# A four-block transformer on eight cores: unsplit f32 products, f32 activations in PSUM, and new orders of work

**Profiler page.** The page is one execution under the profiler, slowest core; times in us unless marked ns, Lnnn a source line. Parts: engine busy times, 40 slices in busy tenths (PEclk is TensorE's granted clock), DMA queues, the critical chain, the costliest instruction groups (busy, mean ns, idle before and its releaser), DMA issues.

```text
span 170.0 us, 2538 instructions; the slowest of 8 cores (166.8 to 170.0 us)
## 1 busy us (share of the span) xinstructions
PE 143.7 (85%) x872; PEld 127.1 (75%) x872; DVE 127.3 (75%) x262; ACT 73.6 (43%) x127; POOL 97.5 (57%) x75
## 2 busy tenths in 40 slices
PE   4829999868699599998269999956999999987993
PEld 3627899758496488887169989856988888975893
DVE  1269389949998959898983899997789545768182
ACT  3117477438611546849720856540021223380350
POOL 1428699936745273939950799999898300002330
PEclk9975999999999879999965999997899999999999
DMA  4899999000000003982000000000020000000001
GB/s 101 144 403 181 359 332 237 39 2 0 4 0 0 2 0 120 348 288 114 0 2 4 0 0 0 4 0 0 0 62 0 4 0 0 0 0 2 4 0 62
DMA packets 3324, 11.96 MB, mean 70 GB/s; under 512 B 368, under 2 KB 752, under 8 KB 2800
## 3 DMA queue, kind: packets, MB, share of 16 engines
q1 hardware_dynamic: 3312, 11.81, 23.3%
HBM read 11.54 MB, written 0.26 MB: 69 GB/s over the span
## 4 chain that ended last, share of the span: by engine, by line
PE 52%; DVE 20%; DMA 11%; issue 9%; ACT 4%; POOL 1%; SPq 1%; DVEq 0%; ACTq 0%
PE ps L911 33%; PE ps L1096 7%; DMA wo_raw<-in_wo 6%; DMA x<-in_x 5%; PE ps L927 4%; PE ps L1080 3%; DVE xn L365 2%; PE ps L1181 2%; PE ps L948 2%; DVE stats L673 1%; DVE w1b_l L330 1%; DVE den L743 1%; DVE w0b_l L330 1%; DVE w0a_l L330 1%; ACT hh L578 1%
## 5 line engine op out<-in xcount | busy, mean ns | idle before, releaser
L472 POOL TENSOR_TENSOR rstd<-vare,mhalf 128x2 f32<-128x2 f32 (+1 forms) x14 | 11.6, 831 | 46.3 <-DVE vare L682 46.1
L927 PE MATMUL ps<-ones 128*128 128x512 f32 x56 | 19.2, 492 | 2.4 <-ACT ones L502 2.4
L577 ACT ACTIVATE hf<-ps,cols 128x512 f32<-128x512 f32 x16 | 11.0, 688 | 19.2 <-PE ps L911 18.4
L346 DVE TENSOR_TENSOR hl<-hf,hh 128x512 fp32r<-128x512 f32 x14 | 16.9, 1206 | 3.3 <-ACT hh L578 2.7
L911 PE MATMUL ps<-w1b_h,hh 128*128 128x256 f32 x32 | 11.1, 346 | 8.0 <-issue 8.0
L496 POOL TENSOR_TENSOR x<-x,rowc 128x512 f32<-128x512 f32 x10 | 14.7, 1479 | 3.1 <-DVE xn L365 2.5
L927 PEld LDWEIGHTS ps<-ones 128*128 128x128 f32 x56 | 12.7, 242 | 4.9 <-ACT ones L502 2.4
L673 DVE BATCH_NORM_STATS2 stats<-x 128x6 f32<-128x256 f32 x26 | 9.8, 416 | 7.2 <-DMA x<-in_x 7.0
L911 PEld LDWEIGHTS ps<-w1b_h,hh 128*128 128x128 f32 x32 | 8.0, 249 | 8.6 <-issue 8.6
L365 POOL TENSOR_SCALAR xn<-x,mv,rstd 128x256 f32<-128x256 f32 x8 | 12.6, 1580 | 0.3
L948 PE MATMUL ps<-cols,xn 128*128 128x128 f32 x36 | 6.6, 309 | 5.5 <-DVE xn L365 5.4
(11 more groups left out here) (253 smaller groups left out, 524.1 us busy)
## 6 DMA issues: line engine op xcount, KB each, us to landing
wo_raw<-in_wo SPq DMA_DIRECT2D x1, 2048.0 KB, 10.2
rowc<-in_rows SPq DMA_DIRECT2D x1, 1152.0 KB, 11.8
x<-in_x SPq DMA_DIRECT2D x4, 256.0 KB, 7.8
f1raw<-in_f SPq DMA_DIRECT2D x1, 1024.0 KB, 18.7
f2raw<-in_f SPq DMA_DIRECT2D x1, 1024.0 KB, 21.2
w0a_raw<-in_w0a SPq DMA_DIRECT2D x1, 512.0 KB, 13.4
w0b_raw<-in_w0b SPq DMA_DIRECT2D x1, 512.0 KB, 13.8
w1a_raw<-in_w1a SPq DMA_DIRECT2D x1, 512.0 KB, 14.4
```

The lines of the kernel that those rows point to most:

```text
L346: eng.tensor_tensor(hl[u % 2][:, f, :], hf[:, i % HF, :], f32(hh[u % 2][:, f, :]), ALU.subtract).then_inc(h_lo[f], 1)
L472: nc.gpsimd.tensor_tensor(rstd[:, n % 4, 0:w], vare[:, n % 4, 0:w], mhalf[:, 0:w], ALU.pow).then_inc(rstd_ready, 1)
L577: nc.scalar.activation(hf[:, i % HF, :], ps[:, 2 + i % 2, :], func, bias=bias)
L927: mm(ps[:, 1 if at[0] in (6, 7, 8) else 0, :], ones[:], ones[:].rearrange("p (a n) -> p a n", a=1).to_broadcast([P, 4, P]), start=True, st ...
```

**Starting point.**

| | before |
|---|---|
| time, median of 3 runs | 172.34 us (171.85 to 172.6) |
| the profiled execution: span of its slowest core | 170.0 us |
| the profiled execution: spans of all cores | 166.8 to 170.0 us |
| mean granted TensorE clock | 0.93 to 0.95 |
| busy: PE / DVE / ACT / POOL | 143.7 / 127.3 / 73.6 / 97.5 us |
| chain that ended last, by engine | PE 52%, DVE 20%, DMA 11%, issue 9%, ACT 4% |
| PE idle in front of a matmul with no cause shown ("issue") | 8.0 us |
| window 80 to 90 us: PE / DVE busy | 5.07 / 8.72 us |

**Task.**

```python
x = x + attn0(ln(x))     # q, k = relu(x Wq), relu(x Wk); vk = v_pad k^T per head; out = vk q / last row; out @ Wproj + b
x = x + moe(ln(x))       # expert 0: gelu(x W0a + b0a) W0b + b0b; expert 1: relu(x W1a + b1a) W1b + b1b
                         # each token takes the expert with the larger gate
x = x + attn1(ln(x))     # 16 heads: att = softmax(q k^T / sqrt(128)) over CHANNELS (128 x 128 per head)
                         # (att v) laid out as (T, 2048), then @ Wo + bo
x = x + ffn(ln(x))       # w ternary: clip(round(w / mean|w|), -1, 1); gelu(x w1 + b1) w2 + b2
```

**Patch.**

1. Unsplit f32. vk, M, proj, scores, values and output of the two attentions read plain f32 operands in one matmul instead of three fp32r ones, so the splitting of wv, proj, q, v, bv, XK, BD, M, O, B, R, PT and Z is gone. The row of bv enters by a VectorE operation behind the product.
2. Mixture. The f32 activation is written back to its PSUM bank (four banks in turn, HB = 4) instead of three SBUF buffers (HF = 3), and the subtraction reads it from there.
3. Front. x is loaded as four pairs first; wk and the columns go by ScalarE's queue. The sum of keys becomes a row by a transpose of a broadcast column. Of the low parts of the mixture's weights, VectorE keeps 2 halves of 8, where it had 6.
4. Normalizing for blocks 2 and 3 (`N.1`, `N.2`) moves to ScalarE as scale and shift; the comparison of `ft` moves from GpSimd to VectorE; the probabilities are normalized ahead of their transposes.
5. All four orders are new: `s` stands ahead of `RW.3`, and the softmax runs beside it.

```diff
-HF = 3
+HB = 4
 PE_ORDER = """
-heat.0 T.0.0 heat.3 T.0.1 heat.4 K.0 T.0.2 K.1 T.0.3 X.0 K.2 X.1 K.3 X.2 q.0 X.3 q.1 ks xk q.2 q.3 vk OT.0 heat.6 M
-OT.1 pr.0 pr.1 OT.2 heat.7 T.1.0 pr.2 heat.8 T.1.1 OT.3 H.0.0 H.0.1 pr.3 H.0.2 H.0.3 T.1.2 H.1.0 H.1.1 Y.0.0 H.1.2
-H.1.3 T.1.3 Y.0.1 H.2.0 Y.1.0 H.2.1 H.2.2 fs Y.1.1 H.2.3 H.3.0 ws H.3.1 Y.2.0 H.3.2 H.3.3 Y.2.1 G.0 Y.3.0 Y.3.1 G.1
-RW.0 RW.1 G.2 G.3 RW.2 kb.0 kb.1 kb.2 RW.3 s.0 s.1 z.0 t.0 z.1 t.1 o.0 o.1 heat.1 T.3.0 heat.2 T.3.1 heat.5 h3.0 h3.1
-h3.2 h3.3 y3.0 y3.1 y3.2 y3.3
+heat.4 heat.0 T.0.0 heat.3 T.0.1 K.0 q.0 T.0.2 X.0 T.0.3 K.1 q.1 K.2 X.1 K.3 X.2 X.3 ks xk q.2 vk q.3 OT.0 M OT.1 pr.0
+pr.1 OT.2 pr.2 heat.8 T.1.0 T.1.1 heat.7 OT.3 H.0.0 pr.3 H.0.1 H.0.2 H.0.3 T.1.2 H.1.0 H.1.1 H.1.2 Y.0.0 H.1.3 T.1.3
+Y.0.1 H.2.0 H.2.1 H.2.2 Y.1.0 Y.1.1 H.2.3 H.3.0 ws H.3.1 H.3.2 H.3.3 fs Y.2.0 Y.2.1 Y.3.0 Y.3.1 G.0 RW.0 G.1 G.2 G.3
+RW.1 RW.2 kb.0 kb.1 kb.2 s.0 s.1 RW.3 t.0 z.0 z.1 t.1 o.0 o.1 heat.2 T.3.0 T.3.1 h3.0 h3.1 h3.2 h3.3 y3.0 y3.1 y3.2
+y3.3 heat.1 heat.5
 """
 DVE_ORDER = """
...
-K.3 lW.w1b.0 lW.w0b.0 lW.w1b.1 kx ks lD.0 xk nd.0 lN.0 vk nd.1 lvk OT.0 nd.2 M nd.3 OT.1 pr.0 S.1.0 pr.1 N.1.0 OT.2
...
+vk lD.2 M nd.2 lW.w1a.1 lD.3 pr.0 S.1.0 pr.1 S.1.1 nm.1.0 nd.3 nm.1.1 T.1.0 T.1.1 pr.2 S.1.2 pr.3 nm.1.2 lH.0.0 mk.0
...
+p.1 ft.5 z.0 z.1 o.0 S.3.0 o.1 S.3.1 N.3.0 ft.6 T.3.0 N.3.1 T.3.1 ft.7 h3.0 h3.1 lg.0 h3.2 lg.2 h3.3 lg.3 y3.3
 """
 POOL_ORDER = """
...
+lW.wk S.0.0 S.0.1 lW.wq S.0.2 S.0.3 lR.0.0 B.0.3 B.0.0 lR.0.1 lR.0.3 B.0.1 lR.0.2 B.0.2 lW.w0b.0 lW.w0a.1 lN.1 lN.2
+lW.w0a.0 S.1.0 lW.w1b.1 S.1.1 lN.3 S.1.2 bdiff lW.w1a.0 B.1.2 lW.w1b.0 S.1.3 B.1.0 B.1.1 wf lW.wo0 lW.wo3 S.2.0 B.1.3
 """
...
                 elif kind == "H":
-                    if i >= HF:
-                        act.wait_ge(h_lo[(i - HF) % FT], (i - HF) // FT + 1)
-                    nc.scalar.activation(hf[:, i % HF, :], ps[:, 2 + i % 2, :], func, bias=bias)
-                    nc.scalar.activation(hh[e][:, f, :], ps[:, 2 + i % 2, :], func, bias=bias).then_inc(h_act, 1)
+                    bank = ps[:, 2 + i % HB, :]
+                    nc.scalar.activation(hh[e][:, f, :], bank, func, bias=bias)
+                    nc.scalar.activation(bank, bank, func, bias=bias).then_inc(h_act, 1)
+                elif kind == "N":
+                    normal_rows(act, *at)
...
                 elif kind == "p":
                     nc.vector.reciprocal(rs[:, hs], ssum[:, hs]).then_inc(rs_ready, 1)
+                    for h in (2 * a, 2 * a + 1):
+                        last = nc.vector.tensor_scalar(S[:, h, :], S[:, h, :], rs[:, h:h + 1], None, ALU.mult)
+                    last.then_inc(p_ready, 1)
...
                 elif kind == "ft":
-                    dve.wait_ge(f_below, j + 1)
+                    nc.vector.tensor_scalar(below, r, nthr[:, i:i + 1], None, ALU.is_lt).then_inc(f_below, 1)
+                    dve.wait_ge(f_below, j + 1)
                     nc.vector.scalar_tensor_tensor(t, r, thr[:, i:i + 1], below, ALU.is_gt,
                                                    ALU.subtract).then_inc(f_tern, 1)
...
                 elif kind == "pr":
                     for i in range(2):
-                        for h in range(CH):
-                            terms += three(Oh[:, p % 2, h, ts], Ol[:, p % 2, h, ts], Mh[:, h, :], Ml[:, h, :])
-                        last = product(ps[:, 4 + p % 2, i * C:(i + 1) * C], terms)
+                        last = product(ps[:, 4 + p % 2, i * C:(i + 1) * C],
+                                       [(O[:, p % 2, h, ts], M[:, h, :]) for h in range(CH)])
                 elif kind == "z":
-                        for c in range(CH):
-                            terms += three(wh["v"][:, c, hs], wl["v"][:, c, hs], Rh[:, c, rs_], Rl[:, c, rs_])
-                        terms += three(wh["bv"][:, hs], wl["bv"][:, hs], wosh[:, rs_], wosl[:, rs_])
-                        last = product(ps[:, 4 + a, rs_], terms)
+                        last = product(ps[:, 6 + a, cs], [(raw["v"][:, c, hs], Rf[:, c, cs]) for c in range(CH)])
                 elif kind == "o":
-                    for h in (2 * a, 2 * a + 1):
-                        last = product(ps[:, 4 + a, h % 2 * C:(h % 2 + 1) * C],
-                                       three(PTh[:, h, :], PTl[:, h, :], Zh[:, h, :], Zl[:, h, :]))
+                    product(ps[:, 4 + a, 0:C], [(PT[:, h, :], Zf[:, h, :]) for h in (2 * a, 2 * a + 1)])
```

More of the change, by code:

```diff
@@ L221, in transformer @@
         raw["wo"], wh["wo"], wl["wo"] = split("wo", [P, TB, 2 * C], late)
[L222 to L226, removed]
+        raw["k"], wh["k"], wl["k"] = split("k", [P, CH, QH * D1], late)
+        for k in "qv":
+            raw[k] = place(f"{k}_raw", [P, CH, QH * D1], F32, late)
+        wos = place("wos", [P, 2 * C], F32, late)
         fold = scratch[:].rearrange("p (t c) -> p t c", t=2)
@@ L237, in transformer @@
         w_in = {k: sem(f"weight_{k}_loaded") for k in WEIGHTS}
[L238 to L239 removed]
+        SPLIT = ("wk", "wq", "w0a", "w0b", "w1a", "w1b", "k")
+        w_hi = {k: sem(f"weight_{k}_hi") for k in (*SPLIT, "wo")}
+        w_lo = {k: sem(f"weight_{k}_lo") for k in (*SPLIT, "wo0", "wo1", "wo2", "wo3")}
         wo_in, f_in = sem("wo_loaded"), sem("ffn_loaded")
@@ L295, in turned, with turn_free @@
         def turned(item):
-            return turn(item) + 1
+            return earlier(SPLIT_TURNS, item, PE_PLAN) + 1
+        def turn_free(eng, j):
+            if j >= 2:
+                before = [i for i in PE_PLAN if i[0] in TURNS][j - 2]
+                if before[0] in SPLIT_TURNS:
+                    eng.wait_ge(xT_lo, turned(before))
+                else:
+                    eng.wait_ge(xT_hi, j - 1)
         def tiles(k, p):
@@ L345, in low_hidden @@
             wait(eng, h_lo[f], u)
-            eng.tensor_tensor(hl[u % 2][:, f, :], hf[:, i % HF, :], f32(hh[u % 2][:, f, :]),
+            eng.tensor_tensor(hl[u % 2][:, f, :], ps[:, 2 + i % HB, :], f32(hh[u % 2][:, f, :]),
                               ALU.subtract).then_inc(h_lo[f], 1)
@@ L415, in load_x @@
                 sp.dma_start(x[:, 2 * p:2 * p + 2, :], x_in[:, 2 * p:2 * p + 2, :]).then_inc(x_in_s[p], 16)
[L417 to L421, removed]
+            for p in range(PAIRS):
+                load_x(p)
             load("wq", wq)
-            load_x(3)
             load("wv", wv)
@@ L500, in _ @@
         def _(act):
+            act.dma_start(raw["wk"][:], wk).then_inc(w_in["wk"], 16)
+            act.dma_start(cols[:], columns).then_inc(cols_in, 16)
             act.wait_ge(ones_set, 2)
@@ L794, in _ @@
                     fold_wo(dve)
-                elif kind == "lwf":
-                    dve.wait_ge(fold_hi, 1)
-                    nc.vector.tensor_tensor(foldl[:], fold[:, 0, :], f32(foldh[:]), ALU.subtract).then_inc(fold_lo, 1)
-                elif kind == "ws":
-                    dve.wait_ge(ws_hi, 1)
-                    nc.vector.tensor_tensor(wosl[:], ps[:, 4, :], f32(wosh[:]), ALU.subtract).then_inc(ws_lo, 1)
                 elif kind == "evG":
@@ L812, in _ @@
                 elif kind == "evR":
-                    for c in range(CH):
-                        dve.wait_ge(r_hi, c + 1)
-                        nc.vector.tensor_tensor(Rl[:, c, :], ps[:, 6 + c, :], f32(Rh[:, c, :]),
-                                                ALU.subtract).then_inc(r_lo, 1)
+                    dve.wait_ge(r_filled, 1)
+                    nc.vector.tensor_copy(Rf[:, 1, :], ps[:, 7, :]).then_inc(r_ready, 1)
                 elif kind == "kb":
@@ L851, in _ @@
                     nc.vector.reciprocal(rs[:, hs], ssum[:, hs]).then_inc(rs_ready, 1)
[L852 to L863 removed]
+                    dve.wait_ge(rs_ready, a + 1)
+                    for h in (2 * a, 2 * a + 1):
+                        last = nc.vector.tensor_scalar(S[:, h, :], S[:, h, :], rs[:, h:h + 1], None, ALU.mult)
+                    last.then_inc(p_ready, 1)
+                elif kind == "z":
+                    a, = at
+                    dve.wait_ge(z_filled, a + 1)
+                    dve.wait_ge(ws_ready, 1)
+                    dve.wait_ge(w_in["bv"], 16)
+                    for h in (2 * a, 2 * a + 1):
+                        cs = slice(h % 2 * C, (h % 2 + 1) * C)
+                        last = nc.vector.scalar_tensor_tensor(Zf[:, h, :], wos[:, cs], bvc[:, h:h + 1], ps[:, 6 + a, cs],
+                                                              ALU.mult, ALU.add)
+                    last.then_inc(z_ready, 1)
                 elif kind == "o":
@@ L991, in _ @@
                 elif kind == "ks":
-                    pe.wait_ge(kdiag_ready, 1)
+                    pe.wait_ge(kcol_ready, 1)
+                    pe.wait_ge(k_lo, PAIRS)
+                    pe.wait_ge(cols_in, 16)
+                    for h in range(CH):
+                        last = nc.tensor.transpose(ps[:, 1, h * P:(h + 1) * P], kcol[:, h:h + 1].to_broadcast([P, P]), ident)
```

(84 more changed lines are left out.)

227 lines of the change are left out of this document (89 added, 138 removed).

**Predicted.** VectorE mostly ends the waits up to the mixture, TensorE and VectorE alternate in it, and block 3 is TensorE's. Gains of 13.5 us, less 2 us for new waits, give 161 us, range 154 to 168.

**After the run.** Change in run time: -7.1%.

| | before | after |
|---|---|---|
| time, median of 4 runs | 172.09 us | 159.88 us (159.25 to 160.62) |
| ratio after/before, 95% interval | | 0.929 (0.923 to 0.935) |
| span of the profiled core | 170.0 us | 158.4 us |
| VectorE / GpSimd busy | 127.3 / 97.5 us | 107.8 / 68.7 us |

A forecast was written before the change was run, and what follows sets the result against it.

The forecast's parts named there:

- Front: Start of the kernel: weight subtractions leave the chain, four of VectorE's six halves go to GpSimd; 2 us gained.
- Attention of block 1: From 34 to 58 us: five subtractions, the diagonal and two normalizings leave a VectorE over 90% busy; 5 us gained.
- Mixture: Mixture: subtractions from PSUM about 0.6 us against 1.2 from SBUF, four banks let TensorE run ahead; 5 us with the fold.
- The fold on GpSimd: Mixture: VectorE's bias step took 4.51 us beside 5.22 us of folding; the fold stays, so only part is counted.
- Block 3: Block 3: scores' splits and Z's subtraction leave, softmax hides behind Wo's products, two ternary steps give some back; 1.5 us gained.
- TensorE's price of an f32 product: Products of 256 columns: 0.43 us estimated from transposes, against 0.36 for three fp32r, about 20% dearer; 128 columns cheaper.
- New waits: Whole kernel: an allowance of 2 us lost to new waits, taken off the summed gain.
- the ternary steps: Near the end, ahead of block 4's transposes: give some gain back; in the slower case, chance 0.09, they add 1.5 us.

**Why the prediction was right, and where single steps missed.**

161 us were forecast, 159.88 us measured, with the interval of the ratio from 0.923 to 0.935. The main cause is the one the forecast named: VectorE does less, in its own time and in collisions with GpSimd, and TensorE waits less for it. On the slowest cores TensorE's idle time fell by 6.2 us (26.3 to 20.1) and its busy time by 5.4 us (143.7 to 138.3). (Differences between runs are taken here from their ratios to the kernel before, which took 173 us beside the later runs, and not from the times themselves.)

The run that shows it kept all new orders and banks and gave VectorE back the normalizings of two blocks, three halves of weight splitting, the split projection and the activations in SBUF: it took 170.53 us, so 10.2 of the 12.2 us gained were gone. TensorE's idle time rose from 20.1 to 28.1 us with it, its busy time only from 138.3 to 140.2 us. Run alone, the normalizings cost 4.3 us, the split projection 3.5 and the activations in SBUF 1.2 us, 9.0 together; the three halves of weights weren't run alone.

What this run kept is worth the other 2 us, in the presence of that work. Against the kernel before, TensorE was 3.5 us less busy in it (140.2 in place of 143.7 us) and idled 1.8 us more. Part of that is the clock of the mixture, 0.98 in place of 0.91, which came with what the run kept; part is block 3, 17.8 us in place of 19.3. How the new orders would do alone, on the old kernel, wasn't tried.

Point by point:

- **Front, forecast 2 us.** 1.2 us were measured. TensorE was busy for 9.7 of the 10 us from 20 to 30 us before the change, so little could be gained there, as the forecast said.
- **Attention of block 1, forecast 5 us.** 4.7 us were measured. With the projection alone split again, the kernel took 163.94 us (3.5 us more), and the mixture started 2.3 us later. The forecast read VectorE as over 90% busy from 34 to 58 us; the trace has 20.6 of 24 us, 86%. And 2.1 of the 4.7 us are TensorE's busy time, of which 1.4 us are six unread matmuls that the change left out.
- **Mixture, forecast 5 us.** 7.1 us were measured up to the first product of the scores' keys: this term was too small. The forecast leaned on the activations read from PSUM and on the four banks. Their subtractions did fall from 1206 to 683 ns, but with them alone back in SBUF the kernel took 161.69 us, a rise of 1.2 us that the noise could hold. What the forecast gave no price in this stage was the move of the normalizings to ScalarE: with only these back on VectorE the kernel took 165.17 us, 4.3 us more. In that run a pair of them took 2.66 us on VectorE beside GpSimd's bias additions, against 1.1 us on ScalarE. Of the 7.1 us, 4.1 are TensorE's idle time and 3.1 its busy time, at a granted clock of 0.98 in place of 0.91. Before the change, the clock was 0.50 for 6 us behind a standstill of 4.7 us, which the forecast saw but counted without what the clock lost behind it. With the work given back to VectorE the clock stayed at 0.98, while TensorE idled 11 us in shorter waits: so this part of the gain belongs to what that run kept.
- **The fold on GpSimd, counted in part.** Right in kind: VectorE steps of 0.42 and 0.17 us alone still took 2.63 and 2.24 us beside it, where before two steps took 4.51 us. With the fold left out the kernel took 158.18 us, 2.9 us less; about 1.5 us of that are the fold's, as an estimate from the stretch up to the first product of the scores' keys (69.1 us in place of 70.6). Most of the rest lies in block 4, where the clock didn't fall on the slowest core of that execution.
- **Block 3, forecast 1.5 us.** 1.6 us were measured, but not for the reasons given. The forecast counted low parts and the softmax, and little from TensorE's products; 1.0 us is TensorE's busy time (17.8 to 16.8 us) and 0.5 us its idle time. That the size came out is in part luck.
- **TensorE's price of an f32 product.** The step was badly founded. It priced them from four transposes in 0.85 us; these ran at a granted clock of 0.50, and at the full clock four take 0.44 us. A real f32 product is dearer than a transpose of as many columns. The values' eight products of 256 columns stand on the chain with 3.69 us, so 0.46 each against 0.36 for the three fp32r ones: 28% dearer, where the forecast said about 20%. Two errors nearly cancelled: the low clock doubled the price of a transpose, and a product costs twice a transpose. Even so the values got cheaper, because 12 of the 36 fp32r matmuls that they took before (about 4.4 us together) were for the row of bv, which VectorE now adds. The eight products of the scores, of 128 columns, took 1.70 us (127.24 to 128.94 us), 0.21 each, against 24 fp32r ones in 2.62 us before, 0.33 for three. In block 3 these two make TensorE's work about 1.6 us shorter; the four products of the output take some of it back (as an estimate 1.84 us at 0.46 each, where twelve fp32r ones took 1.44).
- **New waits, forecast 2 us lost.** Block 4 got 3.0 us longer, and mostly for a cause that the forecast didn't name. It thought of the ternary steps; but two runs of unread matmuls, 10 of 512 columns, had been moved from the transposes of block 4 to behind the last product. TensorE was busy for only 1.5 of the 4 us around the transposes, the granted clock then fell to 0.50, and the first product took 6.1 us where it had taken 3.9. With the two runs put back and nothing else changed, the clock was 1.00 there, that product took 4.2 us, and the kernel took 158.45 us, 2.3 us less. Block 4 was then still 1.1 us longer than before the change; 0.9 us of it stand behind the first product, where a VectorE subtraction took 1.66 us (0.69 before) beside a bias addition of GpSimd. That is the kind of wait that the forecast allowed for; no run tests it.

The changed kernel there, by microseconds (window, length, then busy us and instructions of PE, weight loads, DVE, ACT and POOL, granted clock, share of DMA, GB/s):

```profile
140.00:141.00 1.00, 0.61 (x5) 0.21 (x3) 0.87 (x4) 0.00 (x0) 0.69 (x1) 1.00 0.00 0
141.00:142.00 1.00, 0.27 (x2) 0.03 (x1) 0.96 (x3) 0.68 (x2) 0.22 (x1) 1.00 0.02 8
142.00:143.00 1.00, 0.12 (x1) 0.16 (x2) 0.62 (x2) 0.99 (x1) 0.00 (x0) 0.86 0.00 0
143.00:144.00 1.00, 0.53 (x2) 0.13 (x2) 0.01 (x1) 0.59 (x2) 0.00 (x0) 0.50 0.00 0
...
148.00:149.00 1.00, 1.00 (x7) 1.00 (x6) 0.00 (x0) 0.72 (x2) 0.00 (x0) 0.50 0.00 0
149.00:150.00 1.00, 1.00 (x8) 1.00 (x8) 0.84 (x2) 0.26 (x2) 0.34 (x1) 0.72 0.00 0
```

A clock of 0.50 is 1.2 GHz, 1.00 is 2.4 GHz. The fall follows a stretch in which TensorE was busy for 0.61, 0.27 and 0.12 us of three microseconds; it lasts until past 149 us, through most of the first product. It isn't the same everywhere: from the transposes to the end of this product six cores of the execution took 9.8 us, one 8.8 and one 7.5. In the timeline, pairs of its matmuls start 0.42 us apart up to 149.32 us and 0.24 us apart from 149.67 us on:

```profile
148.90 0.63 PE L876 MATMUL ps<-xTh,f1t 128*128 128x256 f32 x2
149.32 0.51 PE L876 MATMUL ps<-xTl,f1t 128*128 128x256 f32 x2
149.67 0.40 PE L876 MATMUL ps<-xTh,f1t 128*128 128x256 f32 x2
149.91 0.40 PE L876 MATMUL ps<-xTl,f1t 128*128 128x256 f32 x2
```

That the sum came out within 1.2 us is in part luck: the mixture gave 2.1 us more than forecast, block 4 took 1.0 us more than was allowed, and the front gave 0.8 us less.

**What to carry to other kernels.**

Look for the engine that ends TensorE's short waits, and price what leaves it, in its stretched and not only its free duration: here moving 16 small normalizings (about 0.41 us each where nothing collides) to a half-idle ScalarE was worth more (4.3 us) than speeding up VectorE's largest group of the page (1.2 us, within the noise), as most of its slow instances ended no wait of TensorE. When TensorE's filler matmuls are moved, read the granted clock of the stretch that they leave, on all cores: it can fall on some and not on others, and a run that changes something else can then gain or lose 2 us by it. Take a duration as a price only from a stretch at the clock at which the new work will run.

**What the runs showed of the hardware.**

- Collisions of VectorE and GpSimd hit the smallest steps too: a comparison on 128x2 elements took 2.24 us beside the fold and 0.17 us without it. Subtractions with one operand in PSUM stayed at a mean of 683 ns, beside the same GpSimd work that stretched those with both in SBUF to a mean of 1068 ns. The Trainium skill, "SBUF — State Buffer", section "Who interferes with whom", says that a VectorE instruction with two SBUF inputs contends with a GpSimd instruction that reads SBUF; the two kinds of subtraction agree with it. The comparison reads only one tensor from SBUF. For such an instruction in a mode that uses both ports, which it says `tensor_scalar` can enter, the same section of the Trainium skill says that whoever issues first holds the ports for the whole instruction and the other fully blocks. The comparison ran from 78.29 to 80.53 us, and the first of two GpSimd additions, which took 4.93 us together from 78.05 us on, ended at about 80.5 us (an estimate: half of the pair), which agrees.
- An f32 product of 256 columns took 0.46 us, while four f32 transposes of 128 columns took 0.44 us together, both at the full clock: by columns, the product costs about twice the transpose. In the timeline an f32 product stands as two matmul instructions, a transpose as one.
- The cores of one execution run the same program, yet the granted clock fell on some and not on others: between the transposes of block 4 and its second product the changed kernel's cores took 7.5, 8.8 or 9.8 us, at a clock of 1.00 to 0.65.

The eight products of the scores, and the first product behind them (timeline of the changed kernel):

```profile
127.24 1.95 PE L876 MATMUL ps<-Bf,q_raw 128*128 128x128 f32 x16
128.94 0.47 PE L1059 MATMUL ps<-wo_h,xrh 128*128 128x512 f32 x1
```
